# Edge stage of a graph layer: one product for the scores, one-hot rows from a TensorE product, another order of the additions

**Profile.** One profiled execution on the slowest core, in us unless ns is written; L12 is line 12 of the kernel. 1 busy time (PEld: TensorE's weight loads), 2 busy tenths in 40 slices (PEclk: granted clock), 3 DMA queues, 4 the chain that ended last, 5 costly groups with the idle time before them and its releaser, 6 DMA issues. The chain is left out here.

```text
span 4314.5 us, 73431 instructions
## 1 busy us (share of the span) xinstructions
PE 3500.4 (81%) x21705; PEld 1746.8 (40%) x21975; DVE 2786.9 (65%) x5414; ACT 2160.6 (50%) x5896; POOL 1778.3 (41%) x1851
## 2 busy tenths in 40 slices
PE   7889888867777777777777667777779999999999
PEld 5333322223333333333333333333336666666666
DVE  7777555558888888887888888878863333333333
ACT  3545455426656666665666666666533333333332
POOL 2555465546555555555555565555500000000000
PEclk9999899979999999999999999999967999999999
DMA  6555577766666666666666666666521000000000
GB/s 199 159 166 170 184 233 247 239 195 189 193 186 192 194 192 187 189 195 190 188 189 198 191 189 191 194 190 194 171 62 69 9 1 9 9 9 0 9 9 9
DMA packets 387332, 623.97 MB, mean 145 GB/s; under 512 B 82504, under 2 KB 258087, under 8 KB 386736
## 3 DMA queue, kind: packets, MB, share of 16 engines
q1 hardware_dynamic: 289410, 355.73, 26.5%
q0 software_dynamic: 90464, 252.97, 21.0%
q10 hardware_dynamic: 7104, 11.01, 0.8%
HBM read 521.26 MB, written 98.17 MB: 144 GB/s over the span
## 5 line engine op out<-in xcount | busy, mean ns | idle before, releaser
L1695 POOL DMA_INDIRECT s_rows<-scratch_src_rows,s_idx_w x1356 | 1307.9, 965 | 920.6 <-issue 343.9
L1797 ACT ACTIVATE s_enc<-s_ps_f 128x1024 f32<-128x1024 f32 x452 | 458.9, 1015 | 642.3 <-DMA scratch_step_parts<-m_e_parts 488.6
L1753 PE MATMUL s_ps_a<-s_rows,s_hot_e 128*64 128x264 f32 x3616 | 543.4, 423 | 266.5 <-issue 129.8
L1923 DVE SCALAR_TENSOR_TENSOR s_enc<-s_enc,s_a_dst,s_ps_d 128x512 f32<-128x512 f32 x904 | 632.4, 739 | 51.6 <-DMA m_ef<-in_edge_f,kn_tcol_i 31.1
L2369 DVE SCALAR_TENSOR_TENSOR kx_y_all<-e_ps_o,kx_gate,kx_y_all 128x256 f32 (+1 forms) x392 | 173.5, 480 | 685.0 <-PE e_ps_o L2424 685.0
L1998 DVE TENSOR_TENSOR ke_sums<-s_ps_a,ke_sums 128x264 f32 x904 | 384.3, 425 | 287.3 <-remote 208.7
L2005 DVE TENSOR_TENSOR s_rows<-s_rows,s_ps_x 128x1024 f32<-128x1024 f32 x452 | 545.6, 1207 | 15.5 <-ACT s_a_w L1852 12.0
L1866 ACT ACTIVATE s_hot_e<-k_iota_row,s_rel_w 128x64 f32<-128x64 f32 x1808 | 480.5, 339 | 1.8 <-PE s_ps_a L1753 1.8
L1753 PEld LDWEIGHTS s_ps_a<-s_rows,s_hot_e 128*64 128x64 f32 x3616 | 254.1, 143 | 503.1 <-issue 382.1
L2383 ACT ACTIVATE ke_sums<-e_ps,kx_b,kx_g 128x448 f32<-128x448 f32 x224 | 162.1, 724 | 513.7 <-PE e_ps L2403 513.7
L1707 PE MATMUL s_ps_f<-s_feat,k_w_rows 128*128 128x512 bf16 x681 | 235.3, 401 | 213.9 <-ACT s_enc L1797 135.5
(11 more groups left out here) (278 smaller groups left out, 4581.1 us busy)
## 6 DMA issues: line engine op xcount, KB each, us to landing
s_table<-scratch_dst_parts SPq DMA_DIRECT2D x904, 96.0 KB
s_rows<-scratch_pre_rows SPq DMA_DIRECT2D x113, 528.0 KB
s_relb<-scratch_rel_rows SPq DMA_DIRECT2D x226, 256.0 KB
scratch_pre_rows<-kn_x_all SPq DMA_DIRECT2D x57, 528.0 KB
scratch_pre_rows<-n_rows SPq DMA_DIRECT2D x56, 528.0 KB
s_rows<-scratch_src_rows,s_idx_w POOLq DMA_INDIRECT x1356
s_feat<-scratch_step_parts SPq DMA_DIRECT2D x226, 54.0 KB
s_pen_w<-scratch_pen_rows SPq DMA_DIRECT2D x228, 48.1 KB
```

The lines of the kernel that those rows point to most:

```text
L1695: pool.indirect_dma_start(out=rows[:, d % R, m, :], out_offset=None, in_=scr["src_table"], in_offset=bass.IndirectOffsetOnAxis(ap=idx_w[:, ...
L1753: last = PE.matmul(ps_a[t * WN:(t + 1) * WN, sub, 0:SRC_W], hot_e[:, d % 3, 2 * sub + t, :], rows[:, d % R, 2 * sub + t, :], start=True, s ...
L1797: A.activation(enc[:, d % 3], ps_f[:], ACT.Relu).then_inc(enc_made, 1)
L1923: V.scalar_tensor_tensor(out=enc[:, d % 3, c, :], in0=enc[:, d % 3, c, :], scalar=a_dst[:, c:c + 1], in1=ps_d[:, c, :], op0=ALU.add, op1=A ...
```

**Old kernel.**

| | before |
|---|---|
| median of 3 runs | 4312.8 us (4301.0 to 4320.22) |
| profiled execution, its own time | 4316.51 us |
| its span in the profile | 4314.5 us |
| TensorE busy | 3500.4 us (81%) |
| VectorE busy | 2786.9 us (65%) |
| ScalarE busy | 2160.6 us (50%) |
| GpSimd busy | 1778.3 us (41%) |

**Task.**

```python
h = (x @ W.T).reshape(n, H, D)
h_src, h_dst = h[src], h[dst]
alpha = einsum('ehd,hd->eh', h_src, a_src) + einsum('ehd,hd->eh', h_dst, a_dst)
enc = relu(edge_attr @ edge_W.T + edge_b).reshape(-1, H, D)
alpha = alpha + sum(enc * h_dst, axis=-1)
alpha = where(alpha >= 0, alpha, 0.2 * alpha)
amax = segment_max(alpha, dst)
ex = exp(alpha - amax[dst])
attn = ex / maximum(segment_sum(ex, dst)[dst], 1e-10)
out = segment_sum(h_src * attn[..., None], dst)
```

**Modification.** In the edge stage:

- ScalarE adds `a_dst` to the rectified codes (`lift`, two activations), and VectorE multiplies codes and spread rows in one plain product of 1024 columns (before: two fused add-and-multiply instructions of 512 columns).
- The one-hot rows of the aggregation come from a TensorE product (`place`): with r the relative target of an edge, 1 - n² + 2nr - r² is 1 where n = r and at most 0 elsewhere. The factors are integers held in bf16, r² in two parts; from the second step on, the product adds the new edges and subtracts those of the step before in the same PSUM. One Relu of ScalarE writes the rows. The four distances per step are gone, as is the load of `edge_rel`.
- The rows of r and r² (`spots`) are written to DRAM in the start stage and come beside the edge features in the tile `feat`, on partitions that held zeros.
- TensorE: the aggregation stands right behind the table products, ahead of encoding and reducing; `place` stands behind those.
- VectorE: the first addition stands ahead of the weighing, the second behind it. ScalarE: the exponentials are put into the rows at the beginning of a step.

In the start stage the transposes that made `edge_rel` go; squares, their split into two parts and seven stores of `spots` come.

```diff
@@ stage_start: VectorE @@
+                    elif i == 26:
+                        V.tensor_tensor(sq[0:SP], rel[0:SP, :, 1:GE + 1], rel[0:SP, :, 1:GE + 1], ALU.mult).then_inc(sq_made, 1)
...
@@ lay_out: the constants of place @@
+    n_ = np.arange(WN)
+    hi = 1 - n_ * n_ - (1 - n_ * n_) % 32
+    spot = np.zeros((2, P, 2 * TG, WN), np.float32)
+    spot[0, 0], spot[0, 1] = hi, 1 - n_ * n_ - hi
+    for m in range(2 * TG):
+        spot[:, 64 + m, m] = 2 * n_
+        spot[:, 64 + 2 * TG + m, m] = spot[:, 64 + 4 * TG + m, m] = -1
+    spot[1, 64 + 6 * TG:64 + 12 * TG] = -spot[1, 64:64 + 6 * TG]
...
@@ stage_edges: SyncE @@
                 def load_feat(g):
                     u = g % RP
-                    wait(sp, enc_done, 2 * (g - RP + 1))
-                    sp.dma_start(feat[3:FR, u].rearrange("f a e -> f (a e)"), scr["step_parts"][g].unsqueeze(0).to_broadcast([3, EP, 4 * GE])).then_inc(feat_in[u], 16)
+                    wait(sp, enc_done, min(D, 2 * (g - RP + 1)))
+                    wait(sp, spot_done, 2 * (g - RP + 1 - HS))
+                    if g >= HS:
+                        sp.dma_start(feat[64:64 + 6 * TD, u, :, 0:P], scr["spots"][2 * (g - HS):2 * (g - HS) + 2].rearrange("x c k m q -> (c k m) x q")).then_inc(feat_in[u], 16)
+                    if 2 * g < D:
+                        sp.dma_start(feat[3:FR, u].rearrange("f a e -> f (a e)"), scr["step_parts"][g].unsqueeze(0).to_broadcast([3, EP, 4 * GE])).then_inc(feat_in[u], 16)
...
@@ stage_edges: TensorE @@
+                def place(d):
+                    g, x = d // 2 + HS, d % 2
+                    pe.wait_ge(feat_in[g % RP], feat_due(g))
+                    wait(pe, hote_made, d)
+                    wait(pe, sc_made, min(NW, (d + LAG - 2) // KW))
+                    fresh = d == 0 or (d + LAG - 2 < D and (d + LAG - 2) % KW == 0)
+                    PE.matmul(ps_h, feat[:, g % RP, x, 0:P], spot[:, 0 if fresh else 1, :], start=False, stop=True, skip_group_check=True).then_inc(spot_done, 1)
...
-                    if tau + 2 < D:
-                        encode(tau + 2)
-                    if k > 0 and tau <= D:
-                        reduce(tau - 1)
...
                     if tau >= LAG + 1:
                         aggregate(tau - LAG - 1)
+                    if tau + 2 < D:
+                        encode(tau + 2)
+                    if k > 0 and tau <= D:
+                        reduce(tau - 1)
+                    if 0 <= tau - LAG + 1 < D and not (k == 0 and 0 < w <= NW):
+                        place(tau - LAG + 1)
...
@@ stage_edges: ScalarE @@
+                def lift(d):
+                    act.wait_ge(rect_made, d + 1)
+                    for c in range(2):
+                        last = A.activation(enc[:, d % 3, c, :], enc[:, d % 3, c, :], ACT.Identity, bias=a_dst[:, c:c + 1])
+                    last.then_inc(enc_made, 1)
...
                 def one_hot(d):
-                    w, k = win(d)
-                    if k == 0:
-                        act.wait_ge(relw_in[w % 2], 16 * (w // 2 + 1))
+                    act.wait_ge(spot_done, d + 1)
                     wait(act, summed[1], d - 2)
-                    for m in range(TD):
-                        A.activation(hot_e[:, d % 3, m, :], keep["iota_row"][:, 0:WN], ACT.Abs, bias=rel_w[:, w % 2, k * TD + m:k * TD + m + 1]).then_inc(dist_made, 1)
-                    act.wait_ge(dist_made, TD * (d + 1))
-                    A.activation(hot_e[:, d % 3], hot_e[:, d % 3], ACT.Relu, scale=-1.0, bias=one[:, 0:1]).then_inc(hote_made, 1)
+                    A.activation(hot_e[:, d % 3].rearrange("p m n -> p (m n)"), ps_h, ACT.Relu).then_inc(hote_made, 1)
...
+                    if k != 3 and 0 <= tau - LAG < D:
+                        put_exps(tau - LAG)
...
+                    if k == 3 and 0 <= tau - LAG < D:
                         put_exps(tau - LAG)
-                    if 0 <= tau - LAG + 1 < D:
+                    if 0 <= tau - LAG + 1 < D and not (k == 0 and 0 < w <= NW):
                         one_hot(tau - LAG + 1)
+                    if tau + 2 < D:
+                        lift(tau + 2)
...
@@ stage_edges: VectorE @@
                 def multiply(d):
                     dve.wait_ge(enc_made, d + 1)
-                    for c in range(2):
-                        dve.wait_ge(spread[c], d + 1)
-                        V.scalar_tensor_tensor(out=enc[:, d % 3, c, :], in0=enc[:, d % 3, c, :], scalar=a_dst[:, c:c + 1], in1=ps_d[:, c, :],
-                                               op0=ALU.add, op1=ALU.mult).then_inc(prod_made[c], 1)
+                    dve.wait_ge(spread[0], d + 1)
+                    dve.wait_ge(spread[1], d + 1)
+                    V.tensor_tensor(enc[:, d % 3], enc[:, d % 3], ps_d[:], ALU.mult).then_inc(prod_made, 1)
...
-                    if 0 <= tau - LAG < D and chain != 3:
-                        weigh(tau - LAG)
+                    if tau >= LAG + 1:
+                        add(tau - LAG - 1, 0)
                     if chain == 0:
                         forwards(w - 1)
...
-                    if tau >= LAG + 1:
-                        add(tau - LAG - 1, 0)
+                    elif chain == 3 and tau % 2 == 1 and tau + 3 < D:
+                        spreader((tau + 3) // 2)
+                    if 0 <= tau - LAG < D and chain != 3:
+                        weigh(tau - LAG)
```

More of the change, by code:

```diff
@@ L247, in stage_start @@
         flags = s.sb("flags", [P, SB, 2])
-        edge_rel = s.sb("edge_rel", [P, SP, SB, TG])
+        sq = s.sb("sq", [P, SB, GE])
+        sq_parts = s.sb("sq_parts", [P, 2, SB, GE], BF16)
         edge_idx = s.sb("edge_idx", [P, SP, SB, TG], I32)
@@ L302, in stage_start @@
         turned_ = s.sem("turned")
-        rel_put = s.sem("rel_put")
+        sq_made = s.sem("sq_made")
+        spots_made = s.sem("spots_made")
+        spots_out = s.sem("spots_out")
         idx_put = s.sem("idx_put")
@@ L348, in _ @@
                             sp.dma_start(keep["b_rows"][part:part + 1, :], keep["b_parts"][:, part, :]).then_inc(b_laid, 16)
+                    if 36 <= i < 42:
+                        sp.wait_ge(bf_made, 2)
+                        sp.wait_ge(spots_made, 2)
+                        kind, past_ = (i - 36) // 2, i % 2
+                        y = (rel_b[0:SP], sq_parts[0:SP, 0], sq_parts[0:SP, 1])[kind]
+                        to = scr["spots"][past_:past_ + 4 * SP, past_, kind].rearrange("(p d) m q -> p d (m q)", d=4)
+                        sp.dma_start(to, y.rearrange("p (d s) e -> p d (s e)", d=4)).then_inc(spots_out, 16)
+                    if i == 42:
+                        first_past = scr["spots"][0, 1].rearrange("k m q -> (k m q)").unsqueeze(0)
+                        sp.dma_start(first_past, rel_b[0:1].rearrange("p b e -> p (b e)")[:, 0:6 * TG * P]).then_inc(spots_out, 16)
                     if 12 <= i < 36 and i % 2 == 0:
@@ L361, in _ @@
                 sp.wait_ge(w_laid, 16 * 12)
+                sp.wait_ge(spots_out, 16 * 7)
             @block.gpsimd
@@ L398, in _ @@
                 pool.dma_start(scr["edge_idx"], edge_idx[:].rearrange("p q b t -> p (q b t)")).then_inc(stored, 16)
-                pool.wait_ge(stored, 16 * 5)
+                pool.wait_ge(stored, 16 * 4)
             @block.tensor
@@ L429, in turn_rows @@
                 def turn_rows(b):
[L430 to L435, removed]
+                    pe.wait_ge(src_made, b + 1)
+                    wait(pe, idx_put, b - 1)
                     for t in range(TG):
-                        x = rel[0:SP, b, 1 + t * P:1 + (t + 1) * P] if b < SB else work[0:SP, b - SB, t * P:(t + 1) * P]
+                        x = work[0:SP, b, t * P:(t + 1) * P]
                         last = PE.transpose(ps_r[b % 2][:, t, 0:SP], x, ident[0:SP, 0:SP])
@@ L453, in _ @@
                     last.then_inc(h_done, 1)
-                    if 12 <= i < 12 + 2 * SB and i % 2 == 0:
-                        turn_rows((i - 12) // 2)
                     if 26 <= i < 26 + 2 * SB and i % 2 == 0:
-                        turn_rows((i - 26) // 2 + SB)
+                        turn_rows((i - 26) // 2)
             @block.scalar
@@ L482, in _ @@
                         A.copy(hs[:, u, :], ps_h[i % RT][:, 0:SRC_W]).then_inc(hs_made, 1)
[L483 to L486, removed]
             @block.vector
@@ L528, in _ @@
                 link(V.memset(ones[:], 1.0))
-                dve.wait_ge(iotas, 4)
+                dve.wait_ge(iotas, 3)
                 link(V.tensor_copy(steps, steps_i))
                 V.tensor_copy(scol[:], scol_i[:])
-                V.tensor_copy(keep["iota_row"][:], iota_i[:])
                 link(V.tensor_copy(keep["iota_p"][:], iota_pi[:]))
@@ L645, in places @@
                         dve.wait_ge(turns_out, 32)
-                    dve.wait_ge(turned_, SB + b + 1)
+                    dve.wait_ge(turned_, b + 1)
```

(94 more changed lines are left out.)

11 lines of the change are left out of this document (removed).

**Predicted.** No engine was taken to fill the edge stage's 4.83 us step; VectorE came nearest to the limit, 3.91 us busy. Savings of 90 + 104 = 194 us gave 4120 us, range 3990 to 4255.

**After the run.** Slower: a run takes 7.7% more time than it did.

The changed kernel takes 4639.3 us, median of 9 runs (4630.44 to 4665.2); the kernel before took 4311.95 us beside it. The ratio is 1.0765, with a 95% interval from 1.0742 to 1.0787: slower by 327 us, where 4120 us were forecast. The profiled execution has a span of 4640.1 us.

The account below looks back on a forecast made before the run.

Parts of the forecast that it names:

- The step that failed: Edge stage, TensorE and VectorE orders: additions' products run beneath the multiplication, saving a quarter of VectorE's idle time, 0.23 us a step, 104 us.
- VectorE's product: Edge stage, VectorE: two products of 512 columns, together 1.40 us, become one of 1024 at 1.21 us; 90 us in all.
- The claim that the gathers leave room: Edge stage, GpSimd: gathers, 0.96 us busy each and about three a step, leave room for a step of 4.4 us.
- the lift: Edge stage, ScalarE: it comes at 1.02 us, the four distances go at 1.06 us a step; no gain and no loss.
- The one-hot product: Edge stage, TensorE: one more bf16 product of 256 columns, 0.29 us on 3.47 us busy a step, fits.
- The start stage: Ahead of the edge stage: its time stays within 10 us.
- The other side: Edge stage: TensorE's order sets the step, table products come 0.3 us later, outweighing VectorE's 0.2 us; 4360 us; slower 0.10.

**Why the prediction was wrong.**

**The main cause.** The forecast was 4120 us, faster by 194 us; measured were 4639.3 us, slower by 327 us. The cause is the new program order on TensorE, which puts the aggregation ahead of encoding and reducing and so takes away 1.14 us of the time by which the table products were ready ahead of VectorE's multiplication. With that order alone put back, everything else of the change kept, the kernel took 4360.0 us; with nothing but the new orders of the three engines, the old work kept, it took 4662.8 us against 4322.2 us of the kernel before beside it.

**The step that failed.** The prediction said that the new order would let each addition's product run beneath the multiplication and take away a quarter of VectorE's idle time, 104 us. The product did: the wait in front of the additions fell from 54.0 us in 172 to 2.7 us in 178 of them. But the idle time of VectorE rose from 0.9 to 1.8 us a step, while its busy time fell by 0.2. The same 1000 us of the stage, before and after (205 and 182 steps; behind the two stretches stand the busy times of TensorE, of its weight loads, of VectorE, ScalarE and GpSimd, then TensorE's granted clock as a share of full speed):

```profile
1500.00:2500.00 1000.00, 718.49 (x5585) 323.61 (x5684) 805.58 (x1432) 613.76 (x1897) 592.31 (x615) 0.94 0.66 190
```

```profile
1500.00:2500.00 1000.00, 710.09 (x5144) 293.19 (x5239) 674.55 (x1092) 554.81 (x1317) 518.62 (x546) 0.88 0.59 170
```

The wait had moved to the multiplication, 1.2 us a step; another 0.4 us stands in front of the weighing (75.0 us in 182 steps). In the kernel before, the table products were run right behind the aggregation, early against their reader: the multiplication started a median of 2.26 us after the profile's end of the last of its table products, and hardly ever waited (0.1 us a step). In the changed kernel encoding, reducing and the one-hot product stand between aggregation and the next table products. The distance fell to 1.12 us, and the wait rose to 1.2 us a step. That reserve was never looked up; only the order on VectorE was followed.

**Why the reserve was needed.** VectorE and ScalarE learn late that TensorE has finished, while GpSimd gathers: between the profile's end of an aggregation and its semaphore lay 1.4 us (median) in the kernel before, and 0.01 us once the gathers were replaced by transfers of the hardware queue. The old order had room for that delay in front of the multiplication, the new one has not. The later product and the late completion both show in the changed kernel's trace: of the 433.8 us of its 195 waits of over 0.3 us in front of the multiplication (370 steps), 158.5 us lie ahead of the profile's end of the table products and 275.3 us behind it. Without gathers the reserve is 1.42 us before and 0.25 us after the change, and with prompt completions the multiplication waits 0.2 us a step instead of 1.2: the changed kernel is then slower by 140 us (4063.5 against 3923.7, one run each), not by 327. Of these 140 us 111 arose between the first and the last multiplication, and 22.5 in front of the stage.

**The gathers' release points.** Each step's second gather waited for the reducing and its third for the aggregation. The change turned the order of these two and left the release points. In 1000 us of the stage GpSimd waited 165.7 us for the reducing, up to 6.1 us at a time, where it had been 11.7 us before. With the two points exchanged the kernel took 4481.7 us, 158 us less. That is about half of the loss, though part of the wait only moved: GpSimd then waited 148.3 us for the aggregation, up to 3.9 us at a time, against 51.2 us. It belongs to the same cause: with TensorE's old order put back and the points unchanged, the wait for the reducing was 13.5 us. The 140 us that stay without gathers and these 158 us are not independent of each other and cannot be added up.

**The terms of the sum.** VectorE's product: 0.2 us a step forecast, 0.18 measured where nothing hides it (busy 3.86 against 3.68 us a step, both without gathers). Right in size, and yet it bought nothing: with all the old orders put back and the new work kept, the multiplications took 2208 us from first to last, before the change 2201. What VectorE saves becomes idle time there. That the gathers set that step is likely, but no run shows it by itself: in the kernel before and in this one they start 1.63 us apart on average, three of them to a step, in runs 1.25 us apart with breaks of 2.3 to 2.4 us (medians) between the runs, and without gathers the step of the kernel before fell from 4.88 to 4.03 us. The claim that the gathers leave room counted only their busy time, 0.96 us each. ScalarE: the lift, its new addition of `a_dst`, was put at 1.0 us by the rectifying; two overlapping activations took 1.33 us, and in no long wait of the multiplication was the lift the last to end. The one-hot product took 0.31 us where 0.29 were given. The start stage was to stay within 10 us: the multiplications began 17 us later, and in the start stage ScalarE waited 22.5 us in all for the stores of the node rows, which share their queue with the new ones, against 4.1 us before.

**The other side.** The prediction did name later table products as the way to a slower end, and priced them at 0.3 us a step, the length of the added product, for 4360 us. The direction and the product were right; the price left out that 1.14 us of the reserve in front of the multiplication goes, after which late completions count, and that the gathers' release points no longer fit.

**What stays open.** Why TensorE's completions are held while GpSimd gathers, the runs do not show. Whether the 111 us that the edge stage stays longer without gathers come from the orders or from the moved work is open too. The part of the lower clock is not separated: the granted clock was 0.88 of full speed against 0.94 (1500 to 2500 us), and 0.97 in the changed kernel without gathers. An estimate from the two rows shown for the step that failed: TensorE is busy 3.90 us a step against 3.50, 0.31 of it for the one-hot product, so its other products took about 0.1 us a step longer, some 45 us in 452 steps; how much of that the step felt is not known.

**What to carry to other kernels.**

Before an order is changed on one engine, write down for each reader how long its input has been ready when it starts: a product that is "early" may be what hides a delay that no row of busy time shows (here 1.4 us). When the order of events turns, look at everything that is released by them, here the gathers, even if its own code is not touched. Work saved on the busiest engine can be worth nothing while something else sets the step (here 0.2 us a step bought nothing); a run that leaves out the suspected work shows what it costs, here about 400 us for the gathers of the kernel before.

**What the runs showed of the hardware.**

In this edge stage TensorE's completions reached other engines late while GpSimd issued indirect DMAs. The waits of VectorE and ScalarE ended mostly 1.75 to 2.5 us after the start of the last gather in the kernel before (382 of 542), less often in the changed one (199 of 485), and a product's semaphore was updated up to 4.7 us after the profile's end of the product (kernel before, 1400 to 3000 us). Not every update is on record while gathers run (for the aggregation 179 of 205), so the medians are of those that are. Without gathers, with the same bytes moved by the hardware queue, the medians were 0.01 to 0.04 us, and the kernel before took 3923.7 us instead of 4322.2. The profile puts many such waits down to "remote", or to a transfer that ended long ago.
